# A layer-3 state scan in three chains, its read-outs summed by TensorE and GpSimd

**Profile.** The page is one execution under the profiler, slowest core; times in us unless marked ns, Lnnn a source line. Parts: engine busy times, 40 slices in busy tenths (PEclk is TensorE's granted clock), DMA queues, the critical chain, the costliest instruction groups (busy, mean ns, idle before and its releaser), DMA issues. The chain is left out here.

```text
span 919.8 us, 10160 instructions; the slowest of 8 cores (912.7 to 919.8 us)
## 1 busy us (share of the span) xinstructions
PE 561.6 (61%) x2687; PEld 303.2 (33%) x2687; DVE 663.3 (72%) x1955; ACT 427.9 (47%) x1080; POOL 287.6 (31%) x288
## 2 busy tenths in 40 slices
PE   4599769849445869897979867688931000000575
PEld 2467553238422323232323323445620000000264
DVE  4721346362478999999998893687768999999655
ACT  3343247513254525454545532365725666666012
POOL 1000000003006989897986760200106222200100
PEclk8889959959775989999998998779975555555565
DMA  8500150000028866665664620000000000000100
GB/s 268 152 14 1 25 160 1 1 1 1 0 56 194 236 173 192 184 181 167 195 189 110 166 46 0 1 0 2 1 1 1 1 1 1 0 1 1 46 1 12
DMA packets 27073, 63.95 MB, mean 70 GB/s; under 512 B 3708, under 2 KB 6664, under 8 KB 26888
## 3 DMA queue, kind: packets, MB, share of 16 engines
q1 hardware_dynamic: 27016, 63.30, 24.9%
HBM read 62.11 MB, written 0.79 MB: 68 GB/s over the span
## 5 line engine op out<-in xcount | busy, mean ns | idle before, releaser
L1542 POOL TENSOR_TENSOR L_W<-l2a_in_row,l2a_uT 128x512 f32<-128x512 f32 x128 | 160.7, 1287 | 38.4 <-DVEq L1702 38.4
L1759 DVE TENSOR_TENSOR_SCAN L_W<-psum,L_W 128x1024 f32<-128x1024 f32 (+1 forms) x82 | 147.2, 1813 | 15.3 <-ACT psum L1484 11.3
L1382 PE MATMUL psum<-l2a_products,ident 128*128 128x512 f32 x256 | 130.7, 636 | 0.0
L2262 ACT ACTIVATE l3a_ring<-l3a_pre 128x32 f32<-128x32 f32 x512 | 106.3, 234 | 49.6 <-DVE l3a_pre L2311 49.3
L2311 DVE TENSOR_TENSOR_SCAN l3a_pre<-psum,l3a_ring 128x64 f32<-128x64 f32 x512 | 121.1, 278 | 5.0 <-POOL l3a_ring L2272 0.8
L1484 ACT ACTIVATE psum<-l2a_deltaT,side_by_side 128x511 f32<-128x511 f32 x128 | 84.0, 685 | 82.2 <-DVE L_W L1759 82.2
L2248 PE MATMUL psum<-turned,l3a_xr 128*128 128x128 f32 x8 | 2.1, 441 | 158.1 <-DVE l3a_xr L2323 158.1
L1554 POOL TENSOR_TENSOR l2a_products<-L_W,l2a_out_row 128x512 f32<-128x512 f32 x51 | 64.8, 1271 | 47.2 <-DVE L_W L1759 45.7
L2272 POOL TENSOR_TENSOR l3a_ring<-l3a_x_in,side_by_side 128x256 f32<-128x256 f32 x64 | 39.3, 626 | 89.7 <-DVE l3a_pre L2311 78.8
L1382 PEld LDWEIGHTS psum<-l2a_products,ident 128*128 128x128 f32 x256 | 49.8, 202 | 46.9 <-issue 41.1
L1511 ACT ACTIVATE l2a_exps<-psum 128x512 f32<-128x512 f32 x64 | 38.2, 598 | 42.8 <-PE psum L1346 42.8
(11 more groups left out here) (560 smaller groups left out, 1182.9 us busy)
## 6 DMA issues: line engine op xcount, KB each, us to landing
l2a_in_row<-l2a_row_store SPq DMA_DIRECT2D x64, 512.0 KB, 4.1
l2a_out_row<-l2a_row_store SPq DMA_DIRECT2D x51, 256.0 KB, 4.4
side_by_side<-in_side_by_side_dram SPq DMA_DIRECT2D x1, 2321.0 KB
L_W<-in_L_ffn_W_dram SPq DMA_DIRECT2D x1, 2048.0 KB
L_W<-in_L_ffn_wi_dram SPq DMA_DIRECT2D x1, 2048.0 KB, 10.7
l0a_wmod<-in_L_wmod_dram SPq DMA_DIRECT2D x4, 384.0 KB, 8.8
l3b_mask<-_ffn_attention_mask_dram SPq DMA_DIRECT2D x1, 1024.0 KB, 5.1
turned<-in_turned_dram SPq DMA_DIRECT2D x1, 512.0 KB, 6.7
```

Source lines behind the costliest of these rows:

```text
L1382: ins = nc.tensor.matmul(total[:, :], m.ident[:, :], products[:, p % SUMMED, i, :], start=(p == 0 and i == 0), stop=(p == PAIRS - 1 and i ...
L1542: nc.gpsimd.tensor_tensor(inputs[:, n % INPUTS, :], in_row[:, p % LOADS_IN, n % 2, :], uT[:, :], ALU.mult)\
L1759: nc.vector.tensor_tensor_scan(state[p % STATES][:, rows, :].rearrange(both), decay[:, rows, :].rearrange(both), inputs[:, at + rows.start ...
L2262: nc.scalar.activation(ring[:, (t + 1) % RING, own, 0], pre[:, own, 1], ACT.Tanh).then_inc(step_done[c], 1)
```

**Old kernel.**

| what | value |
|---|---|
| time, median of 3 runs | 923.68 us (923.44 to 929.85) |
| profiled execution: span of the slowest core | 919.8 us (all cores: 912.7 to 919.8) |
| first scan to last read-out of the mixer's steps | 694.4 to 850.6 us |
| tanh of one chain, L2262, x512 | 234 ns mean, 106.3 us busy |
| read-out, L2302, x256 | 200 ns mean, 51.3 us busy |
| VectorE idle before the scans, all 512 | 5.0 us |
| GpSimd drive for four steps, L2272, x64 | 626 ns mean |
| TensorE granted clock, 700 to 850 us | 0.50 |

**Reference program.**

```python
x_sub = x[:, ::2]
x_sub = x_sub * rsqrt(mean(square(x_sub), -1) + EPS) * g_norm
x_proj, gate = split(einsum('bld,ed->ble', x_sub, w_in) + b_in, 2)
c_sum = Cm.sum(axis=0)                       # 64 numbers
def step(h, xt):                             # h: D x S
    h = tanh(h * A + xt[:, :, None] * Bm)
    y = h @ c_sum + Dv * xt
    return (h, y)
out = scan(step) * silu(gate)
out = repeat(einsum('bld,ed->ble', out, w_out) + b_out, 2, axis=1)
```

**Patch.** The states are split in three chains (22, 21 and 21 states). The read-out leaves VectorE's steps. GpSimd builds a table of 64 diagonal matrices, each with one number of c_sum on its diagonal, in 16 instructions. TensorE multiplies each with the ring's column of that state and sums over the states in PSUM, in pieces of 64, 64, 64 and 32 ring places, each piece after its steps are done; VectorE copies the sums before step 252. The last 33 steps are weighed by GpSimd, eight steps in one instruction, and summed by reductions of VectorE. The ring has 128 places, and ScalarE waits for a piece's sums before it overwrites the places.

```diff
@@ -2192,9 +2192,12 @@
 
     S, HALF, EPS = 64, T // 2, 1e-6
 
-    CHAINS = 2
-
-    RING, BATCH = 64, 4
+    CHAINS = 3
+
+    RING, BATCH = 128, 4
+
+    PIECES, LATE, LATE_BATCH = ((0, 64), (64, 128), (128, 192), (192, 224)), 224, 8
+    TABLE_PART, EARLY = 4, 16
     w, cols = m.w, m.cols
 
     def col(name):
@@ -2214,11 +2217,17 @@
         pre_ready = [L.counter(f"pre_ready{c}") for c in range(CHAINS)]
         step_done = [L.counter(f"step_done{c}") for c in range(CHAINS)]
         out_in_ready, out_made = L.counter("out_in_ready"), L.counter("out_made")
+        c_sum_ready, table_made = L.counter("c_sum_ready"), L.counter("table_made")
+        piece_summed, weighed = L.counter("piece_summed"), L.counter("weighed")
         xr = sb("xr", [P, NT, P])
         ms = sb("ms", [P, NT])
         xs = sb("xs", [P, HALF])
         x_in, gate = sb("x_in", [P, HALF]), sb("gate", [P, HALF])
-        c_sum, scrap = sb("c_sum", [P, S]), sb("scrap", [P, 2, S])
+        c_sum = sb("c_sum", [P, S])
+
+        c_table = sb("c_table", [P, S, P])
+
+        late = sb("late", [P, HALF - LATE + 1, S])
 
         ring = sb("ring", [P, RING, S, 2])
 
@@ -2228,7 +2237,10 @@
         bank = m.bank
         decay = bank[5][:, 0:2 * S].rearrange("p (s two) -> p s two", two=2)
         flat = "p s two -> p (s two)"
-        chains = [slice(c * S // CHAINS, (c + 1) * S // CHAINS) for c in range(CHAINS)]
+        ends = [-(-c * S // CHAINS) for c in range(CHAINS + 1)]
+        chains = [slice(a, b) for a, b in zip(ends, ends[1:])]
+        read = bank[4]
+        late_parts = [(a, min(a + LATE_BATCH, HALF + 1)) for a in range(LATE, HALF + 1, LATE_BATCH)]
 
         with nc.Block() as block:
             @block.tensor
@@ -2243,6 +2255,14 @@
                 for k in range(2):
                     nc.tensor.matmul(bank[k][:, 0:HALF], m.wT[f'L3_in{k}'][:, :], xs[:, :], start=True, stop=True).then_inc(in_made, 1)
 
+                pe.wait_ge(table_made, S // TABLE_PART)
+                for k, (first, last) in enumerate(PIECES):
+                    for c in range(CHAINS):
+                        pe.wait_ge(step_done[c], last - 1)
+                    for i in range(S):
+                        ins = nc.tensor.matmul(read[:, first:last], c_table[:, i, :], ring[:, first % RING:first % RING + last - first, i, 0],
+                                               start=(i == 0), stop=(i == S - 1))
+                    ins.then_inc(piece_summed, 1)
                 pe.wait_ge(out_in_ready, 1)
                 for j in range(NT):
                     ins = nc.tensor.matmul(bank[3][:, j * P:(j + 1) * P], xr[:, j, :], m.wT['L3_out'][:, :], start=True, stop=True)
@@ -2257,6 +2277,9 @@
                 nc.scalar.activation(gate[:, :], bank[1][:, 0:HALF], ACT.Silu, bias=cols[:, ROW_BIN + 1:ROW_BIN + 2]).then_inc(gate_ready, 1)
 
                 for t in range(HALF):
+                    for k, (first, last) in enumerate(PIECES):
+                        if t + 1 == first + RING:
+                            act.wait_ge(piece_summed, k + 1)
                     for c, own in enumerate(chains):
                         act.wait_ge(pre_ready[c], t + 1)
                         nc.scalar.activation(ring[:, (t + 1) % RING, own, 0], pre[:, own, 1], ACT.Tanh).then_inc(step_done[c], 1)
@@ -2265,12 +2288,30 @@
             def _(pool):
                 nc.gpsimd.memset(ring[:, 0, :, 0], 0.0).then_inc(consts_ready, 1)
                 pool.wait_ge(x_in_ready, 1)
+                pool.wait_ge(c_sum_ready, 1)
                 for t in range(0, HALF, BATCH):
                     if t >= RING:
 
                         pool.wait_ge(pre_ready[CHAINS - 1], t - RING + BATCH)
                     nc.gpsimd.tensor_tensor(ring[:, t % RING:t % RING + BATCH, :, 1], bc(x_in[:, t:t + BATCH].unsqueeze(2), [P, BATCH, S]),
                                             bc(w['L3_Bm'][:, :].unsqueeze(1), [P, BATCH, S]), ALU.mult).then_inc(drive_ready, 1)
+                    i = t - EARLY
+                    if 0 <= i < S:
+                        part = slice(i, i + TABLE_PART)
+                        nc.gpsimd.tensor_tensor(c_table[:, part, :], bc(m.ident[:, :].unsqueeze(1), [P, TABLE_PART, P]),
+                                                bc(c_sum[:, part].unsqueeze(2), [P, TABLE_PART, P]), ALU.mult).then_inc(table_made, 1)
+                for a, b in late_parts:
+                    for c in range(CHAINS):
+                        pool.wait_ge(step_done[c], b - 1)
+                    first = a % RING
+                    rows = [slice(first, first + b - a)] if first + b - a <= RING else [slice(first, RING), slice(0, first + b - a - RING)]
+                    at = a - LATE
+                    for row in rows:
+                        n = row.stop - row.start
+                        ins = nc.gpsimd.tensor_tensor(late[:, at:at + n, :], ring[:, row, :, 0], bc(c_sum[:, :].unsqueeze(1), [P, n, S]),
+                                                      ALU.mult)
+                        at += n
+                    ins.then_inc(weighed, 1)
 
             @block.vector
             def _(dve):
@@ -2288,7 +2329,7 @@
                 dve.drain()
                 nc.vector.tensor_tensor(xr[:, :, :], m.h[:, :, :], bc(ms[:, :].unsqueeze(2), [P, NT, P]), ALU.mult).then_inc(xr_ready, 1)
                 dve.wait_ge(c_sum_made, 1)
-                nc.vector.tensor_copy(c_sum[:, :], bank[2][:, 0:S])
+                nc.vector.tensor_copy(c_sum[:, :], bank[2][:, 0:S]).then_inc(c_sum_ready, 1)
                 dve.wait_ge(xr_turned, 1)
                 every_second = bank[6][:, :].rearrange("p (t two) -> p t two", two=2)[:, :, 0]
                 nc.vector.tensor_scalar(xs[:, :], every_second, col('g_norm'), None, ALU.mult).then_inc(xs_ready, 1)
@@ -2297,10 +2338,10 @@
                 dve.drain()
                 dve.wait_ge(consts_ready, 1)
 
-                def read_out(t):
-
-                    nc.vector.scalar_tensor_tensor(out=scrap[:, t % 2, :], in0=ring[:, (t + 1) % RING, :, 0], scalar=1.0, in1=c_sum[:, :],
-                                                   op0=ALU.mult, op1=ALU.mult, accum_out=sums[:, t:t + 1])
+                def read_late(k):
+                    a, b = late_parts[k]
+                    dve.wait_ge(weighed, k + 1)
+                    nc.vector.reduce_sum(sums[:, a - 1:b - 1], late[:, a - LATE:b - LATE, :], axis=AX.X)
 
                 for t in range(HALF):
                     if t % BATCH == 0:
@@ -2310,11 +2351,15 @@
                             dve.wait_ge(step_done[c], t)
                         nc.vector.tensor_tensor_scan(pre[:, own, :].rearrange(flat), decay[:, own, :].rearrange(flat),
                                                      ring[:, t % RING, own, :].rearrange(flat), 0.0, ALU.mult, ALU.add).then_inc(pre_ready[c], 1)
-                    if t:
-                        read_out(t - 1)
-                for c in range(CHAINS):
-                    dve.wait_ge(step_done[c], HALF)
-                read_out(HALF - 1)
+                    for k, (a, b) in enumerate(late_parts):
+                        if t == b + 2:
+                            read_late(k)
+                    if t == HALF - 4:
+                        dve.wait_ge(piece_summed, len(PIECES))
+                        nc.vector.tensor_copy(sums[:, 0:LATE - 1], read[:, 1:LATE])
+                for k, (a, b) in enumerate(late_parts):
+                    if b + 2 >= HALF:
+                        read_late(k)
                 dve.wait_ge(gate_ready, 1)
                 dve.drain()
                 nc.vector.scalar_tensor_tensor(out=sums[:, :], in0=x_in[:, :], scalar=col('Dv'), in1=sums[:, :], op0=ALU.mult, op1=ALU.add)
```

**Estimate beforehand.** The layer-3 mixer's step was taken as bound by a full VectorE and the scan-tanh chain. Faster steps gain 11 us, less about 2, 1.5 and 1 us given back: about 6.5 us faster, 918 us, range 909 to 934.

**Outcome.** The kernel now needs 1.2% more time.

The changed kernel takes 938.26 us (median of 6 runs, 932.3 to 940.48), before in the same session 925.55 us. The ratio is 1.012, with a 95% interval from 1.0074 to 1.0165: about 11 us slower (the two medians lie 12.7 us apart). The prediction was 918 us, with a range of 909 to 934.

A forecast was written before the change was run, and what follows sets the result against it.

The forecast's parts named there:

- the clock: TensorE's pieces in the layer-3 mixer: clock up from 1.2 to 2.4 GHz within about 12 us, halving a 29 us piece.
- the fit: Fourth piece on TensorE, may start at step 223, VectorE waits at step 252: just fits, 1 us of wait at most.
- The rival named: TensorE's clock stays down, fourth piece ends near step 290, VectorE waits 20 us, kernel about 937 us; one case in four.
- The price of a call: TensorE's pieces, two instructions a call: 0.46 us a call at 1.2 GHz, from a stream of 63 columns.
- The last piece's size: TensorE's pieces have 64 calls each, two instructions a call; a piece is 29 us, 53 steps, at 1.2 GHz.
- The gain of the steps: Layer-3 mixer's loop of scan and tanh: about 0.045 us a step faster, 11 us in 256 steps.
- what they give back: Costs against the faster steps: reductions and copy about 2 us, tail 1.5 us, GpSimd's table 1 us.
- the copy, the reductions and the table: Three reductions of 512 elements and one copy in VectorE's loop, about 2 us; GpSimd's table beside the scans, 1 us.
- The table: GpSimd's table, built beside the scans: costs 1 us.
- The tail: Behind the last step GpSimd weighs eight more steps (1.27 us), then one more, then VectorE reduces: 1.5 us.
- A misread row: VectorE's scan price from two sizes, (1813 - 278) / 960 = 1.6 ns an element: 44 elements take about 0.245 us.
- What bounds the step: Layer-3 mixer, 0.60 us a step: VectorE full with two scans and a read-out; one chain alone needs 0.59.

**Why the prediction was wrong.**

The main cause of the measured 11 us: VectorE waits 19.1 us, three steps before the end of the scan, for the sums of TensorE's fourth piece. TensorE ran all four pieces at 1.2 GHz (granted clock 0.50), 27.5 us each; the third ended at 831.4 us, the fourth at 858.8, and VectorE wanted it at 839.8. With the fourth piece left to GpSimd and VectorE instead, the wait was gone and the kernel took 914.74 us against 922.75 before (ratio 0.9916, 0.9898 to 0.9934); with TensorE reading the upper 16 bits of both factors as bf16 at the same four pieces, half the instructions and about a quarter of the time, it took 912.8 us (one run).

From the first scan to the product with the gate, in us:

| kernel | stretch | VectorE's wait for TensorE |
|---|---|---|
| before: two chains, read-outs on VectorE | 156.0 | none |
| changed: three chains, four pieces | 166.2 | 19.1 |
| three chains, three pieces | 148.7 | none |
| three chains, four pieces, TensorE reading the upper 16 bits as bf16 | 147.1 | none |
| three chains, four pieces, twelve filling matmuls of 512 columns (results not used) ahead of each of the first three, one ahead of the fourth | 156.2 to 157.2 | 9.0 to 9.9 |
| the same with four ahead of the fourth, without a stop | 153.0 on one core | 5.0 to 5.9 |
| two chains, three pieces | 160.6 | none |
| three chains alone, read-outs on VectorE | 150.1 | none |

The change adds up from the table: the third chain -5.9 us (150.1 - 156.0), the read-outs off VectorE -3.0 (147.1 - 150.1), the wait +19.1; together +10.2, which is 166.2 - 156.0. The first two depend on the order: with two chains, moving the read-outs cost 4.6 us (160.6 - 156.0, with three pieces), and the third chain on top of that gained 11.9 (148.7 - 160.6).

- *The step that failed: the clock.* The prediction laid three cases in four on the clock rising within about 12 us of narrow matmuls, so that the fourth piece would just fit with at most 1 us of wait. It never rose: on all eight cores the three pieces of 64 columns took 82.6 us together, and windows within the pieces read 0.50 on all eight. None of the rows that the prediction named gave the 12 us. The nearest likeness, a stream of 63 columns with weights of 128 in the layer-3 feed-forward, ran at 0.50 to its end; it lasted 7.4 us, so it didn't rule the 12 us out, but it gave no ground for them either. The profile before also held a row that pointed the other way, a stream of 63 columns whose weights have 63 columns; on core 3 the clock reached 1.00 about 3 us into it (its timeline row, then windows of 1 us):

```profile
892.11 3.32 PE L2468 MATMUL psum<-l3b_kT,l3b_queries 128*63 128x63 f32 x32 [1.82 <-DVEq L2626]
894.00:895.00 1.00, 1.00 (x13) 0.55 0.00 0
895.00:896.00 1.00, 0.44 (x8) 1.00 0.00 0
```

  So the rows of before settled the clock neither way. By the prediction's own prices the fit was also tighter than said: 20.5 us for the third piece (12 at the low clock, the rest at double speed) and 14.5 for the fourth are 35.0 us, and the 61 steps to step 252 are 33.6, which leaves 1.4 us of wait.
- *The rival named was the outcome.* It foretold the fourth piece's end near step 290 and 20 us of wait, at 937 us; measured 19.1 us and 938.26. It had been given one case in four. The price of a call was nearly right, 0.46 us foretold from the narrow matmuls of before and 0.43 measured (27.5 / 64).
- *More than a missing start.* With filling matmuls of 512 columns ahead, the clock rose to 1.00 and stayed there through the 14.5 us of the stream of 64 columns behind them; alone, the same stream didn't raise it in 27.5 us. In the stream of 32 columns, behind four filling matmuls, it fell after 4 to 5 us, without a stop of the engine. The Trainium skill, "TensorE: Matmul & The Clock Gate", part 1, tells of a warm-up by sustained matmul activity, a budget of time and not of a number of matmuls. By that rule each piece would have run at 2.4 GHz after its first microseconds; the trace disagrees here, since the pieces, each 27.5 us of back-to-back instructions and the last two 55 us without a break, stayed at 0.50.
- *The last piece's size.* Halving the columns of a piece saved nothing: 32 columns took 27.4 us and 64 took 27.5. The prediction had counted the piece nearly at its full length. The same page, in its section on LDWEIGHTS, has the time of a load go by the columns of the weights, 128 here at either width; the f32 rows fit that (0.214 us an instruction with 64 and with 32 moving columns), though no run here varied the weights. The bf16 run shows that 128 weight columns alone don't set the pace: at the same granted clock of 0.50 a call took 0.114 us with 64 moving columns and 0.061 with 32.
- *The gain of the steps came nearly as forecast, what they give back was put too high.* Forecast were 11 us from faster steps (0.045 us each) less 4.5 given back, 6.5 net; measured are 8.9 net of the wait. The step went from 0.60 to 0.56 us (332 scans of two chains and 539 of three in 100 us), 0.046 us or 11.7 in 256 steps. From the first to the last scan the kernel gained 10.3 us net of the wait (154.5 before, 163.3 - 19.1 = 144.2 after), so the copy, the reductions and the table took back about 1.4 and not 3 (an estimate, the difference of these two). The table, put at 1 us, shows no cost: while GpSimd built it the steps were no slower (130 scans in the 24 us from 700, 410 in the 76 us after). The tail cost what it was put at: from the last scan to the product with the gate 2.9 us after and 1.5 before, 1.4 against 1.5.
- *A misread row that did no harm.* The prediction took 1813 ns for one scan of 1024 elements. That group mixes 46 scans of 1024 elements (2286 ns) with 36 of 512 (1208 ns), so an element costs 2.1 ns and not 1.6, and a scan of 44 would have been put at 0.236 us in place of 0.245. Measured were 0.248 us for 44 elements and 0.219 for 42; that 0.245 came close to the first is luck.
- *What bounds the step.* That the chain of scan and tanh counts is shown: with two chains and no read-outs on VectorE the step stayed where it was (330 scans in 100 us, 332 before). That the read-outs also had to leave for three chains to pay, as was expected after the result, is refuted: three chains with the read-outs left where they were took 914.05 us against 921.76, in one run each. That is the same ratio, 0.992, as for three chains with three pieces on TensorE (914.74 against 922.75). The part of the change that cost 19.1 us bought at most 3.0 in the stretch, and in the repaired f32 form 1.4 (148.7 against 150.1), which the kernel times don't resolve.

What stays open: why the clock didn't rise for the pieces, and why it fell in the stream of 32 columns and not in those of 64. The filling ahead of it was shorter too, four calls against twelve, and no run here put twelve ahead of 32 columns without a pause. Nor does a run show how long a stream of 64 columns would hold the clock beyond 14.5 us.

**What to carry to other kernels.**

Price matmuls of few columns, each with its own weights, at 1.2 GHz unless a row of the same shape shows otherwise, even if they keep TensorE busy without a gap, and don't expect fewer columns to make them shorter in f32 (32 columns took 27.4 us a piece, 64 took 27.5). When work goes to an idle engine in pieces, sum that engine's queue against the point where the result is awaited; here pieces three and four needed 55 us from 804 us, with 36 us to go. Try each half of a double change alone: the third chain with nothing else gave 5.9 of the 8.9 us that the stretch gained without the wait, and the kernel with it alone was as fast, against its own before, as the one with three pieces.

**What the runs showed of the hardware that was not expected.**

- The same stream ran at either clock: 128 instructions of f32 matmuls with 64 columns and a weight load each stayed at 0.50 for 27.5 us when they began there, and at 1.00 for 14.5 us when they began there, behind twelve matmuls of 512 columns. With 32 columns, behind four of them, the clock fell from 1.00 to 0.50 after 4 to 5 us.
- Read-outs of VectorE cost less than their duration: 0.19 us long, with 0.07 us for the accumulated sum behind, they held the next scan back by 0.12 us (0.19 us where a product of GpSimd ran beside).
- As bf16, with one instruction a call and at the same granted clock of 0.50, the same streams followed their columns: 7.29 us for 64 calls of 64 columns and 3.88 us for 64 calls of 32, where f32 took 27.5 and 27.4.
